# Down product: the half tile's high and low parts on the two halves of the partitions, two matmuls for three

## The diff under test

The last tile of the hidden units now stands twice on the partitions. The low half of the hidden values goes to partitions 64 to 127 of the plane whose partitions 0 to 63 hold their high half, and ScalarE writes the weights' high half a second time, to partitions 64 to 127. One matmul over 128 rows then gives high x high and high x low together; a second one over 64 rows gives weights low x hidden high. All other tiles keep their three matmuls.

```diff
@@ down_hi (ScalarE)
-                e.activation(DWN[(m + 1) % 2][0:kp, 0, k0:k1, :], st, ACT.Copy).then_inc(d_hi, 1)
+                last = e.activation(DWN[(m + 1) % 2][0:kp, 0, k0:k1, :], st, ACT.Copy)
+                if k1 == HT:
+                    last = e.activation(DWN[(m + 1) % 2][P - kp:P, 0, k0:k1, :], st, ACT.Copy)
+                last.then_inc(d_hi, 1)
@@ hidden_rest (VectorE)
                 w = tile_width(j)
+                lo = HIDT[:, j, 1, :] if w == P else HIDT[P - w:P, j, 0, :]
                 e.wait_ge(hid_hi, 2 * j + 1)
-                e.tensor_tensor(HIDT[0:w, j, 1, HALF:D], kept(j)[0:w, :], HIDT[0:w, j, 0, HALF:D],
+                e.tensor_tensor(lo[:, HALF:D], kept(j)[0:w, :], HIDT[0:w, j, 0, HALF:D],
                                 ALU.subtract).then_inc(hid_lo, 1)
                 e.wait_ge(hid_hi, 2 * j + 2)
-                e.tensor_tensor(HIDT[0:w, j, 1, 0:HALF], bank_u(j)[0:w, :], HIDT[0:w, j, 0, 0:HALF],
+                e.tensor_tensor(lo[:, 0:HALF], bank_u(j)[0:w, :], HIDT[0:w, j, 0, 0:HALF],
                                 ALU.subtract).then_inc(hid_lo, 1)
@@ down (TensorE)
-                mm3(pr[:, b * HALF:(b + 1) * HALF], dw[0:kp, 0, k, :], dw[0:kp, 1, k, :],
-                    HIDT[0:kp, k, 0, bs], HIDT[0:kp, k, 1, bs], k == 0, k == HT - 1)
+                dst = pr[:, b * HALF:(b + 1) * HALF]
+                if k < HT - 1:
+                    mm3(dst, dw[:, 0, k, :], dw[:, 1, k, :], HIDT[:, k, 0, bs], HIDT[:, k, 1, bs], k == 0, False)
+                else:
+                    e.matmul(dst, dw[:, 0, k, :], HIDT[:, k, 0, bs], start=False, stop=False)
+                    e.matmul(dst, dw[0:kp, 1, k, :], HIDT[0:kp, k, 0, bs], start=False, stop=True)
```

## The program it belongs to

```python
D_MODEL, D_HIDDEN, RANK = 1024, 2752, 16
gate = _matmul_lora(x, gate_w, gate_a, gate_b)
up = _matmul_lora(x, up_w, up_a, up_b)
hidden = jax.nn.silu(gate) * up                       # 2 x 512 x 2752
out = _matmul_lora(hidden, down_w, down_a, down_b)    # 2 x 512 x 1024
...
x = x + _L1_ffn_ref(_layernorm(x), ...)
```

## The kernel as it stood

| what | value |
|---|---|
| time, median of 3 runs | 1204.28 us (1203.43 to 1204.76) |
| the profiled execution's own time | 1205.12 us |
| its span in the profile | 1203.3 us |
| TensorE matmuls busy | 1143.8 us (95%), 6468 instructions |
| VectorE busy | 796.9 us (66%) |
| ScalarE busy | 479.9 us (40%) |
| mean DMA rate | 69 GB/s |

### Profiler output for the unedited kernel

One profiled execution on the slowest core, in us unless ns is written; L12 is line 12 of the kernel. 1 busy time (PEld: TensorE's weight loads), 2 busy tenths in 40 slices (PEclk: granted clock), 3 DMA queues, 4 the chain that ended last, 5 costly groups with the idle time before them and its releaser, 6 DMA issues.

```text
span 1203.3 us, 16607 instructions
## 1 busy us (share of the span) xinstructions
PE 1143.8 (95%) x6468; PEld 572.3 (48%) x6474; DVE 796.9 (66%) x1589; ACT 479.9 (40%) x719; POOL 149.4 (12%) x141
## 2 busy tenths in 40 slices
PE   4877999899989999989999999999999999999998
PEld 2444554744545444554444444444444444444444
DVE  8999988888983378967766767677676552222220
ACT  6785753772253324444434343343433231101110
POOL 4762340081004000200000000000001000000000
PEclk9997999999999999999999999999999999999999
DMA  9620000132033043202121211212112211111400
GB/s 370 256 86 1 2 1 1 71 93 84 1 105 84 8 133 105 105 1 71 36 71 35 71 58 48 71 35 71 39 50 69 110 58 47 47 48 48 143 24 21
DMA packets 26063, 83.58 MB, mean 69 GB/s; under 512 B 3649, under 2 KB 4289, under 8 KB 25985
## 3 DMA queue, kind: packets, MB, share of 16 engines
q1 hardware_dynamic: 25984, 82.53, 20.3%
HBM read 76.22 MB, written 6.29 MB: 69 GB/s over the span
## 4 chain that ended last, share of the span: by engine, by line
PE 75%; DVE 17%; ACT 5%; issue 2%; DMA 1%; SPq 0%; ACTq 0%; DVEq 0%
PE PAIR L2328 32%; PE PAIR L1970 12%; PE PAIR L1971 12%; PE PAIR L1972 12%; DVE X L1409 2%; PE PAIR L2285 2%; DVE BST L1211 1%; DVE PAIR L1361 1%; DVE POOL L1239 1%; PE PAIR L2055 1%; DVE BST L1212 1%; PE PAIR L2340 1%; DVE X L1282 1%; DVE LORA L1360 1%; DVE LORA L1362 1%
## 5 line engine op out<-in xcount | busy, mean ns | idle before, releaser
L1970 PE MATMUL PAIR<-POOL 128*128 128x512 f16 x688 | 262.0, 381 | 2.1 <-DVE POOL L1452 2.1
L1971 PE MATMUL PAIR<-POOL 128*128 128x512 f16 x688 | 261.8, 381 | 0.0
L1972 PE MATMUL PAIR<-POOL 128*128 128x512 f16 x688 | 261.5, 380 | 0.0
L2328 PE MATMUL PAIR<-XT,POOL 128*128 128x512 f16 (+1 forms) x1056 | 239.0, 379 | 1.0 <-ACT ST L889 1.0
L2328 PEld LDWEIGHTS PAIR<-XT,POOL 128*128 128x128 f16 (+1 forms) x1056 | 102.6, 98 | 120.5 <-issue 2.5
L2328 PE MATMUL PAIR<-X,POOL 128*128 128x512 f16 (+1 forms) x528 | 121.2, 379 | 0.0
L1972 PEld LDWEIGHTS PAIR<-POOL 128*128 128x128 f16 x688 | 67.3, 98 | 82.3 <-issue 1.7
L1970 PEld LDWEIGHTS PAIR<-POOL 128*128 128x128 f16 x688 | 67.2, 98 | 72.6 <-issue 5.1
L1971 PEld LDWEIGHTS PAIR<-POOL 128*128 128x128 f16 x688 | 67.2, 98 | 64.7 <-issue 0.4
L1580 DVE SCALAR_TENSOR_TENSOR STG<-STG,PAIR 128x1024 f32<-128x1024 f32 (+2 forms) x32 | 28.1, 884 | 93.0 <-PE PAIR L2340 89.1
L923 ACT ACTIVATE POOL<-STG 128x1024 f16<-128x1024 f32 (+2 forms) x32 | 25.0, 788 | 145.8 <-DVE STG L1580 145.8
(11 more groups left out here) (291 smaller groups left out, 1769.2 us busy)
## 6 DMA issues: line engine op xcount, KB each, us to landing
STG<-in_gate_w SPq DMA_DIRECT2D x21, 512.0 KB, 3.6
STG<-in_up_w SPq DMA_DIRECT2D x21, 512.0 KB, 4.3
STG<-in_ctx_t SPq DMA_DIRECT2D x16, 512.0 KB, 4.4
STG<-in_ctx SPq DMA_DIRECT2D x16, 512.0 KB, 4.4
STG<-in_down_w SPq DMA_DIRECT2D x16, 512.0 KB, 3.5
POOL<-in_ctx SPq DMA_DIRECT2D x12, 512.0 KB, 11.0
X<-in_x SPq DMA_DIRECT2D x8, 512.0 KB, 9.7
out_t<-X SPq DMA_DIRECT2D x16, 256.0 KB, 3.0
```

The lines of the kernel that those rows point to most:

```text
L1970: e.matmul(dst, l_hi, r_hi, start=first, stop=False)
L1971: e.matmul(dst, l_hi, r_lo, start=False, stop=False)
L1972: return e.matmul(dst, l_lo, r_hi, start=False, stop=last)
L2328: i = e.matmul(dst, blk[:, a_, k, :], src[:, b_, k, :], start=(opens and k == 0 and n == 0), stop=(k == KD // 2 - 1 and n == 2), skip_grou ...
```

## A guess before measuring

The prediction took TensorE to bound the kernel in the down product. Removing 16 matmuls (3.5 us), less the price of added form changes, gave 1.75 us in blocks 0 to 6 plus 0.44 in block 7: 1202.1 us, range 1200.9 to 1203.3.

## Timing with the edit

About level: a run takes 0.19% less time than it did.

The changed kernel took 1201.82 us (median of 22 runs, 1200.34 to 1204.63), the kernel before 1204.15 us in the runs beside it (22 runs, 1202.28 to 1206.85). The ratio is 0.9981 with a 95% interval of 0.9975 to 0.9988: 2.3 us faster, between 1.4 and 3.0 us, 0.19%.

What follows compares the result with a forecast made beforehand.

Steps and rivals of the forecast that it cites:

- TensorE bounds the stage: Down product: TensorE is busy for all 50 us of a stretch, so work leaving its queue leaves the kernel's end.
- A 64-row matmul costs as much as a full one: Half tile on TensorE: one 64-row matmul costs 0.218 us, so the 16 removed would be worth 3.5 us.
- A change of form has a price: Half tile on TensorE: each switch between 128 and 64 rows costs 0.09 us over the usual distance between matmuls.
- The added copies are hidden: ScalarE: eight added copies of about 0.31 us cost nothing, the engine being idle 32 us ahead of such copies.
- The way to a slower kernel: Half tile: lone 64-row matmuls lose 0.42 us at 14 added changes, 5.9 us, ending at 1206.7 us; chance of slower 0.04.
- The forecast of about 0.18% less: Whole kernel: 1202.1 us, 0.18% less; chances 0.34 faster by over 0.2%, 0.62 within 0.2%, 0.04 slower.

## Review

### Why the prediction was right

The main cause: the half tile, the last one, of 64 rows, needs two matmuls for three, and TensorE, which works without a pause in the down product, sets the end of the kernel. Sixteen matmuls of 0.216 us left its queue (3.46 us), and 14 added changes of form, from 128 rows of the array to 64 or back, took 1.46 us back at 0.104 us each. The stage, from ScalarE's last step ahead of the down product to VectorE's last step, became 1.99 us shorter in the traces (257.42 to 255.43 us), and the time fell by 2.3 us (1.4 to 3.0), to 1201.82 us.

| kernel | matmuls of the half tile | changes of form there | us a block | stage, us |
|---|---|---|---|---|
| before | 48 | 18 | 31.06 | 257.42 |
| changed | 32 | 32 | 30.83 | 255.43 |
| changed, 64-row matmuls side by side | 32 | 18 | 30.62 | 253.95 |
| changed, all of 128 rows with zeros | 32 | 0 | 30.42 | 252.09 |
| all of 128 rows, three matmuls | 48 | 0 | 30.85 | 255.54 |
| before, with the added copy | 48 | 18 | 31.06 | 257.42 |

Two prices, 0.216 us a matmul and 0.104 us a change, give the five differences to the kernel before as 2.0, 3.5, 5.3, 1.9 and 0 us; the traces show 1.99, 3.47, 5.33, 1.88 and 0. The second price is taken from the kernel of three matmuls without a change (1.88 us for 18); the other rows are checks of it.

- TensorE bounds the stage: held. It was busy for 50 of 50 us before and after, and each matmul or change taken out came off the end.
- A 64-row matmul costs as much as a full one, 0.218 us read from five distances: held. With the second matmul's missing rows filled with zeros the distance was 0.216 us.
- A change of form has a price, read as 0.09 us from two distances of the trace before: right in kind, a little too small. With no change of form and three matmuls as before, the stage was 1.88 us shorter, 0.104 us for each of 18. By that price and 0.216 us for a matmul the sum is 2.0 us, where the prediction had 2.2. The medians, at 1.4 to 3.0 us, cannot tell these two apart; the stage, at 1.99 us, does.
- The added copies are hidden: held. In the kernel before with the copies alone a block stayed at 31.06 us and the time at a ratio of 0.9999 (0.9989 to 1.001). The 32 us for which ScalarE was said to be idle ahead of such copies are the sum over six of them, 5.4 us ahead of each, still far more than the 0.31 us of one copy.
- The way to a slower kernel, that a lone 64-row matmul would lose the whole 0.42 us for which the weight load stood idle: fell. The load ahead of a lone one did stand idle for 0.42 us again, but the matmul started 0.31 us behind the 128-row one ahead of it, and the next 128-row one 0.32 us later; of each distance only 0.10 us is over the usual 0.216 us.
- The forecast of about 0.18% less, just inside the bound of 0.2%: the measured 0.19% lies there, but its interval (0.12% to 0.25%) reaches over that bound.

The Trainium skill, on the page "TensorEngine Tiling (Array Packing)" under "Key Properties", says that changing the tiling mode drains TensorE. The traces here agree in so far as the weight load of a new form did not run ahead (979.54 us, with its matmul), at a price of 0.10 us. They do not show the array empty: that matmul starts 0.07 us before the recorded end of the one ahead of it (979.23 us and 0.38 us).

### What to carry to other kernels

When a matmul of 64 rows stands among full ones, count the changes of the array's form as well as the matmuls: here a change cost half as much as a 128x512 matmul, and 14 of them took back about 40% of what 16 matmuls gave. Pad the short tile with zeros to the full number of rows, or put the short matmuls side by side: the same two matmuls, padded, made this stage 3.34 us shorter than the change left it, more than the 1.99 us of the change itself. Where effects are of 0.2%, read them from the length of the stage in the trace: its blocks repeat to 0.01 us, while the time ahead of it differed by up to 2.9 us between the traces (939.89 to 942.80 us).

### What the runs showed of the hardware

The price of a change between 128 and 64 rows did not depend on how many matmuls of one form stood together: (1.71 - 7 x 0.216) / 2 = 0.10 us with six 64-row ones in a row (981.27 to 982.98 us in the kernel before), (1.06 - 4 x 0.216) / 2 = 0.10 us with two (1009.19 to 1010.25 us, with the 64-row ones side by side), and 0.10 us with lone ones. It was also the same in both directions, 0.31 to 0.32 us from start to start.

Not every matmul smaller than its neighbours pays it. The products of the low-rank factors stand among the full ones too. In the kernel before, eight of them over 96 rows and 128 columns had their loads 0.21 us ahead (987.55 for 987.76 us), and the next full matmul started 0.45 us behind the first of them (988.21 us): 0.056 us each, as much as each of the residual's 16 in 0.89 us, with nothing left for a change. A lone one over 96 rows and 64 columns did pay: its load started with it (977.41 us), 0.31 us behind the full one ahead (977.10 us), and the next full one came 0.18 us later (977.59 us) where 0.056 us would do, 0.11 us for each of the two changes. So in these traces the price goes with a change to 64 rows or 64 columns and back, and not with a matmul of 96 rows; other sizes were not tried.
